# Moving the first layer's rope tables from the seventh to the thirteenth round of a delta-rule stage on GpSimd

## What was changed

`first_tables` asks for another item number, and its call moves to another place in GpSimd's order. The same six products run on the same operands, in round 12 (the thirteenth) after both decays of the state instead of in round 6 (the seventh) between the second and the third conv unit. The signal `g_prep`, and the load of the second layer's scales that waits for it, move with them.

```diff
         def first_tables(e, i, *banks):
-            if i == 2:
+            if i == NITEM - 4:
                 prepare(e, 0)
...
                 add_parts(e, n - 1, 7)
                 add_parts(e, n, 0)
                 add_parts(e, n, 1)
-                first_tables(e, n - 4)
                 add_parts(e, n, 2)
                 root_o(e, n - 5)
                 scale_o(e, n - 5)
...
                 decay_state(e, n - 4, 0)
                 add_parts(e, n, 5)
                 decay_state(e, n - 4, 1)
+                first_tables(e, n - 4)
                 spread_beta(e, n)
```

## What the kernel has to compute

```python
x = x + gated_delta_net(layernorm(x))       # 12 heads, DK 64, DV 128: conv of 4 taps, silu,
                                            # S = S*exp(g) + k (v - kS)*beta; o = q S
h = layernorm(x)
for i in range(6):                          # 16 heads of 64, window 32
    q, k, v = split(shift_tokens(h) @ Wqkv[i])
    q = l2norm(q) * q_scale[i]              # k alike, with k_scale[i]
    q = q * cos * scale + rotate_half(q) * sin * scale
    k = k * cos / scale + rotate_half(k) * sin / scale
    h = local_attention(q, k, v) @ Wo[i] + h
    h = ffn(shift_tokens(h)) + h
x = x + h
```

## The kernel as it stood

| what | value |
|---|---|
| median of 3 runs | 784.92 us (781.53 to 795.04) |
| profiled execution, its own time | 786.33 us |
| its span on the slowest core (core 1) | 784.5 us |
| spans of the 8 cores | 771.9 to 784.5 us |
| busy: TensorE, VectorE, ScalarE, GpSimd | 90%, 66%, 62%, 62% |
| mean granted TensorE clock, core 1 | 0.968 |
| GpSimd makes the first tables | 121.09 to 125.25 us, 4.2 us |
| last conv-unit sum of the stage on GpSimd | begins at 255.29 us |
| attention layers' first rope sum | after 330 us |

### Profiler output for the unedited kernel

The page is one execution under the profiler, slowest core; times in us unless marked ns, Lnnn a source line. Parts: engine busy times, 40 slices in busy tenths (PEclk is TensorE's granted clock), DMA queues, the critical chain, the costliest instruction groups (busy, mean ns, idle before and its releaser), DMA issues.

```text
span 784.5 us, 26783 instructions; the slowest of 8 cores (771.9 to 784.5 us)
## 1 busy us (share of the span) xinstructions
PE 705.3 (90%) x11072; PEld 548.7 (70%) x11072; DVE 518.5 (66%) x1012; ACT 486.8 (62%) x866; POOL 487.8 (62%) x497
## 2 busy tenths in 40 slices
PE   5889998999999999757989988999898999999876
PEld 3468887888888887335667766776666777767655
DVE  2577565566566433366778887787686788888951
ACT  2666554555555333325778886786666788887765
POOL 1377566455566322367977896687577788877730
PEclk9999998899999999989999999999898999999997
DMA  7700000000000000002334433233332353331230
GB/s 165 223 2 3 3 3 5 3 2 3 3 3 3 3 3 2 28 1 76 101 90 133 110 82 113 76 83 101 94 88 69 99 137 93 106 83 49 70 88 20
DMA packets 44528, 47.40 MB, mean 60 GB/s; under 512 B 17146, under 2 KB 28536, under 8 KB 44408
## 3 DMA queue, kind: packets, MB, share of 16 engines
q1 hardware_dynamic: 43208, 44.12, 21.1%
q10 hardware_dynamic: 1200, 1.57, 0.7%
HBM read 21.03 MB, written 0.26 MB: 27 GB/s over the span
## 4 chain that ended last, share of the span: by engine, by line
PE 68%; ACT 9%; issue 9%; POOL 5%; DVE 4%; SPq 3%; DMA 2%; ACTq 0%; POOLq 0%; DVEq 0%
PE banks L170 61%; PE banks L180 7%; ACT arena L1250 2%; DMA arena<-in_g_norm_weight 2%; POOL arena L883 1%; POOL arena L1477 1%; ACT arena L1279 1%; ACT arena L1301 1%; DVE arena L777 1%; ACT arena L683 1%; SPq L292 1%; ACT L1325 1%; DMA arena<-arena 1%; POOL arena L935 1%; POOL arena L1461 1%
## 5 line engine op out<-in xcount | busy, mean ns | idle before, releaser
L170 PE MATMUL banks<-arena 64*32 64x64 f32 (+7 forms) x10224 | 606.0, 254 | 51.8 <-issue 18.1
L170 PEld LDWEIGHTS banks<-arena 64*64 64x64 f32 (+3 forms) x10224 | 454.3, 137 | 167.6 <-issue 121.9
L180 PE MATMUL banks<-arena 128*128 128x128 f32 x848 | 121.0, 280 | 25.0 <-POOL arena L1484 9.6
L180 PEld LDWEIGHTS banks<-arena 128*128 128x128 f32 x848 | 96.9, 142 | 65.5 <-issue 27.7
L1477 POOL TENSOR_TENSOR arena<-arena 128x1024 f32<-128x1024 f32 x48 | 113.6, 2371 | 38.6 <-DVE arena L1343 22.5
L1484 POOL TENSOR_TENSOR arena<-arena 128x1024 f32<-128x1024 f32 x48 | 90.2, 1902 | 48.2 <-DVE arena L267 48.2
L883 POOL TENSOR_TENSOR arena<-arena 128x128 f32<-128x128 f32 x96 | 51.1, 535 | 80.3 <-DVE arena L777 74.4
L1243 ACT ACTIVATE arena<-banks 128x1024 f32<-128x1024 f32 x48 | 49.3, 1026 | 73.9 <-PE banks L170 73.9
L777 DVE SCALAR_TENSOR_TENSOR arena<-banks,arena 128x128 f32<-128x128 f32 x192 | 66.3, 349 | 38.7 <-ACT arena L683 28.9
L1343 DVE TENSOR_TENSOR arena<-banks,arena 128x1024 f32<-128x1024 f32 x48 | 58.6, 1221 | 36.5 <-ACT arena L1243 36.4
L1354 DVE TENSOR_TENSOR arena<-banks,arena 128x512 f32<-128x512 f32 x96 | 61.4, 682 | 5.2 <-ACT arena L1243 5.2
(11 more groups left out here) (109 smaller groups left out, 685.0 us busy)
## 6 DMA issues: line engine op xcount, KB each, us to landing
arena<-arena SPq DMA_DIRECT2D x144, 128.0 KB, 2.4
arena<-in_Wqkv SPq DMA_DIRECT2D x18, 512.0 KB, 4.6
arena<-arena SPq DMA_DIRECT2D x84, 64.0 KB, 2.1
arena<-in_Wo SPq DMA_DIRECT2D x6, 512.0 KB
arena<-in_W SPq DMA_DIRECT2D x6, 341.0 KB
arena<-in_Wv ACTq DMA_DIRECT2D x1, 768.0 KB, 10.6
arena<-in_Wg SPq DMA_DIRECT2D x1, 768.0 KB, 9.3
arena<-in_Wo SPq DMA_DIRECT2D x1, 768.0 KB, 9.4
```

The lines of the kernel that those rows point to most:

```text
L170: return e.matmul(o, lhsT, rhs, start=start, stop=stop, skip_group_check=True)
L180: return e.transpose(o, i, mat["ident"][0:n, 0:n])
```

## Timing with the edit

The kernel now needs 1.0% less time.

The changed kernel takes 0.9895 of the time before (95% interval 0.9868 to 0.9923). Of the 784.92 us before, that is 8.2 us less, 776.7 us. Six of its eleven executions were disturbed on one die and are left out of the ratio; the five others took 773.31 to 778.79 us.

The account below looks back on a forecast made before the run. The prediction took the delay in the delta stage to be bound by TensorE, with GpSimd a helper, except in the seventh round. Removing wait and clock drop gave 784.9 - 6.0 = 778.9 us; it predicted 779.0 us, range 775.5 to 783.

Parts of the forecast that it names:

- The six products delayed TensorE by 2.4 us and the clock drop was the wait's consequence: Seventh round: six table products on GpSimd make TensorE wait 2.4 us for a tap sum; clock then falls to 0.50.
- An undisturbed seventh round takes about 21.1 us, so the gain is 6.0 us: Seventh round, 27.1 us before: without wait and drop it takes between 20.3 and 22.0 us, some 21.1; gain 6.0 us.
- If the clock fell for another reason, the wait alone would be won, 2.4 us: Near the seventh round: the clock falls anyway, so only the 2.4 us wait is won; time 782.5 us.
- The new place is free: Thirteenth round: GpSimd idles 7.28 us after its last decay, so the 4.2 us of tables fit with nothing paid back.
- The strongest way to slower: Thirteenth round: late tables delay the last item's turned inverse, TensorE waits in the drain, clock drop moves along; 787 us.

## Review

### Why the prediction was right

The main cause: in the kernel before, the six table products lay on GpSimd between the second and the third tap sum of a round and made the fourth late, for which TensorE waited. TensorE stood still for 2.4 us, and its granted clock fell from 1.00 to 0.50, that is to 1.2 GHz, for some 14 to 17 us on every core. The lines of the kernel before, core 1, from the third tap sum (L883) over GpSimd's scaling of the output (L942) to the fourth, and TensorE's first operation behind the wait (the two columns ahead are start and duration in us):

```profile
125.21 0.46 POOL L883 TENSOR_TENSOR arena<-arena 128x128 f32<-128x128 f32 x1
...
127.13 1.04 POOL L942 TENSOR_TENSOR arena<-arena 128x512 f32<-128x512 f32 x1
128.13 0.87 POOL L883 TENSOR_TENSOR arena<-arena 128x128 f32<-128x128 f32 x2
```

```profile
128.73 0.63 PE L180 MATMUL banks<-arena 128*128 128x128 f32 x4 [2.38 <-POOL arena L883]
```

With the tables left in the seventh round and the standstill filled with products on constants, the clock stayed at 1.00 and the kernel took 0.9916 of its time. By rounds, the wait was worth 1.7 us (21.98 us with the filled wait, 20.30 us undisturbed) and the clock the other 6.1 us of the 7.8 us that two rounds lost on core 1.

- **The six products delayed TensorE by 2.4 us and the clock drop was the wait's consequence.** Right. Filled, the wait brings no drop; moved to the tenth round, the tables make a wait of 2.1 us there and a clock of 0.50 with it, and none near 130 us. One reading was wrong: I took TensorE's 1.35 us of busy time between 125 and 128 us for an aftermath. It is the wait itself, which lasts from 126.35 to 128.73 us; behind it TensorE is busy all the time, only at the low clock. On some cores the clock fell before the wait had ended, on core 2 at about 126.0 us, 1.5 us before TensorE went on. The Trainium skill's "TensorE: Matmul & The Clock Gate", in "Part 1: The HAM clock gate", says that the throttled state is the default and that activity releases it; the filled wait agrees, since products whose results nobody reads held the clock at 1.00.
- **An undisturbed seventh round takes about 21.1 us, so the gain is 6.0 us.** This term was mis-sized. I put the round between its two neighbours of 20.30 and 22.04 us, but the second neighbour began at 142.91 us, when the clock was still at half speed, and was itself 1.0 us too long. (On the core whose clock came back last, 2.5 us behind the round's start, it took 22.96 us; on the one whose clock was back 0.5 us ahead of the start, 21.63 us.) Undisturbed, the seventh round takes 20.29 us and the eighth 21.03 us. The gain is 6.80 + 1.01 = 7.8 us by the trace of core 1 and 8.2 us by the ratio of the times. The other cores fit: the two rounds together took 49.1 to 50.7 us on the eight cores before, and 41.3 us undisturbed, which is 7.8 to 9.4 us. Their spread is that of the low clock: the four cores that had it for about 13.6 us lost 7.8 us, the four that had it for about 17 us lost 8.7 to 9.4 us. The time, 776.7 us by that ratio, lies below the 779.0 us forecast and inside the range of 775.5 to 783 us.
- **If the clock fell for another reason, the wait alone would be won, 2.4 us.** The condition did not hold, and the price was too high: the wait is worth 1.7 us. The wait's own length overstates it, since a regular round has a later wait of 0.6 us for the state update, which the long wait swallowed (that wait shows once more between 112 and 142 us after the change).
- **The new place is free.** Right: the tables run from 257.6 to 260.7 us, GpSimd still idles for 4.20 us behind them, and the stretch from the ninth round's start to the fourteenth's takes 107.13 us against 107.14 us. The products took 3.1 us there and not 4.2 us.
- **The strongest way to slower, tables that delay TensorE in the drain and take the clock drop along.** It did not come. The windows from 255 to 265 us have a granted clock of 1.00 and TensorE busy for 4.98 and 4.80 of 5 us. Its mechanism is real elsewhere: in the tenth round, at their old place between the second and the third tap sum, the same products cost about two thirds of the gain (0.9965 of the time before, interval 0.9919 to 1.0012).
- **What the prediction did not ask: which half of the change does it.** Either. The tables moved to the thirteenth round at their old place gave 0.9891, and the tables kept in the seventh round but put behind the decays gave 0.9887. GpSimd has gaps enough in a full round to catch up; only behind the second tap sum are there too few before the fourth.

### What to carry to other kernels

Price a wait of TensorE by what the granted clock does behind it, and not by its length: here 2.4 us of standing still cost 7.8 to 9.4 us, and 2.1 us in another round 2.9 to 10.3 us, by how long the clock stayed low. So side work of a helper engine goes where the helper has idle time before the next result that TensorE waits for, whichever round that is, and where a wait can't be avoided, products into a bank that is about to be overwritten can keep the clock, as they did here. When an undisturbed length is read from a neighbouring round, check the clock in that round first.

### What the runs showed of the hardware that I had not expected

After the same wait of 2.1 us for the tap sum in the tenth round, the low clock lasted differently on the eight cores of one execution: three had 1.00 again from 197 us on, five stayed at 0.50 until 209 to 212 us. From the start of the tenth round to that of the twelfth, where the changed kernel takes 44.5 us, the three took 2.9 us more and the five 8.9 to 10.3 us more. The stages of the three and the five ended 5 to 8 us apart (312.3 to 313.1 us against 318.2 to 320.0 us). Why is not settled; nothing was run on it.

The second surprise is that the table products themselves were stretched in their old place. The timeline of the kernel before, GpSimd's last two products of the tables and VectorE's product for q and k of another item:

```profile
123.32 1.93 POOL L1461 TENSOR_TENSOR arena<-arena 128x128 f32<-128x128 f32 x2
```

```profile
123.29 1.22 DVE L792 TENSOR_TENSOR arena<-arena 128x1024 f32<-128x1024 f32 x1
```

The pair takes 1.93 us beside VectorE's product, which has both of its inputs in SBUF, and 0.89 or 0.90 us in each of the places without one. In the tenth round it ran beside the same product of VectorE again and took 1.87 us. The stretch is 1.04 us of the 2.4 us wait, if the delay passes on whole, which was not tried alone; the scaling of the output behind the tables took 1.04 us, where it took 1.96 us in the round before, so part of the delay was made up on the way. The Trainium skill's "SBUF — State Buffer", in "SBUF: two separate sides", says that a VectorE operation with two SBUF inputs and a GpSimd operation that reads SBUF exclude each other on a shared pair of ports; the trace agrees, with one product of 1507 ns where the shortest takes 456 ns.
